# Row scatters of an image paced by the steps of two images, with two buffers of rows used in turn

### Which function is being tuned?

```python
# 1. attention over the pixels of an image, one head of width 16
attn = softmax(q @ k / sqrt(16)); x = gamma * (v @ attn.T) + x
# 2. linear attention with 8 heads on the tokens, residual
t = t + L1_attn(layernorm(t))
# 3. mixture of 8 experts, top 2 by a router, residual
gates, idx = top2(softmax(layernorm(t) @ router_w.T))
t = t + sum_over_2(gates * expert[idx](layernorm(t)))     # silu(h1) * h3, hidden 341
```

### Which lines change?

The rows get two buffers, used in turn by even and odd images, so that DVE waits for the scatters of image i-2 instead of i-1. The 16 scatters of an image no longer go in bursts of 12 and 4: those of images 0 and 1 leave one at each head of the next image (8), one at every second exponential behind it (4), and one at each of the attended tiles 1, 3, 6 and 7 of the image after (4); those of image 2 leave two at each head of image 3. Each is released by a semaphore of that step. The clearing at the start covers both buffers. The buffers `x_hi` and `x_lo` of the experts become parts of `lnT_hi` and `lnT_lo`. The scatters of image 3, in the expert tiles, stay where they are.

```diff
-    SCATTERS_FIRST = 12
...
-        ln2x = sb("ln2x", [P, 2, TILES, XW])
-        ln2 = ln2x[:, 0, :, 0:C]
+        ln2_rows = sb("ln2_rows", [P, 2, 2, TILES, XW])
+
+        def ln2x(i):
+            return ln2_rows[:, i % 2]
+
+        def ln2(i):
+            return ln2_rows[:, i % 2, 0, :, 0:C]
...
-        x_hi = [sb(f"x_hi{b}", [P, P], F32R) for b in range(2)]
-        x_lo = [sb(f"x_lo{b}", [P, P], F32R) for b in range(2)]
+        x_hi, x_lo = ([part[:, b * P:(b + 1) * P] for b in range(2)] for part in (lnT_hi, lnT_lo))
...
             def norm2(i, h):
                 if h == 0:
-                    if i >= 1:
-                        dve.wait_ge(xs_stored[i - 1], 2 * TILES * 16)
+                    if i >= 2:
+                        dve.wait_ge(xs_stored[i - 2], 2 * TILES * 16)
...
-            V.memset(ln2x[:], 0.0).then_inc(consts_made, 1)
+            V.memset(ln2_rows[:], 0.0).then_inc(consts_made, 1)
...
-            def image(i, first=False):
-                for which in range(2):
-                    rstds(i, which)
-                if not first:
-                    scatter_rows(i - 1, range(SCATTERS_FIRST))
+            def image(i):
+                for n, which in ((1, None), (3, 0), (6, 1), (7, None)):
+                    if i >= 2:
+                        pool.wait_ge(den_ready, i * TILES + n + 1)
+                        k = 2 * TILES - 4 + (1, 3, 6, 7).index(n)
+                        scatter_rows(i - 2, range(k, k + 1))
+                    if which is not None:
+                        rstds(i, which)
+                for hd in range(HEADS):
+                    pool.wait_ge(vh_high, i * HEADS + hd + 1)
+                    if i == IMAGES - 1:
+                        scatter_rows(i - 1, range(2 * hd, 2 * hd + 2))
+                    elif i >= 1:
+                        scatter_rows(i - 1, range(hd, hd + 1))
                 rstds(i, 2)
-                if not first:
-                    scatter_rows(i - 1, range(SCATTERS_FIRST, 2 * TILES))
+                if 1 <= i < IMAGES - 1:
+                    for m in range(1, TILES, 2):
+                        pool.wait_ge(S[1].drained, S[1].after(i + 1, "scores", m // 2))
+                        k = HEADS + m // 2
+                        scatter_rows(i - 1, range(k, k + 1))
                 if i < IMAGES - 1:
                     rstds(i, 3)
```

More of the change, by code:

```diff
@@ L513, in turn_ln2 @@
                 pe.wait_ge(uses.drained, uses.before(i, "ln2", h))
-                turn_half(bank, ln2, h).then_inc(uses.filled, 1)
+                turn_half(bank, ln2(i), h).then_inc(uses.filled, 1)
             def route(i, h):
@@ L633, in hidden13 @@
                     for n, (x_part, w_part) in enumerate(((hi, w13_hi), (hi, w13_lo), (lo, w13_hi))):
-                        last = mm(dst, x_part[:], w_part.rearrange("p (e h) -> p e h", h=HID2)[:, bass.ds(e, 1), cols].rearrange("p a h -> p (a h)"), start=(n == 0), stop=(n == 2))
+                        last = mm(dst, x_part, w_part.rearrange("p (e h) -> p e h", h=HID2)[:, bass.ds(e, 1), cols].rearrange("p a h -> p (a h)"), start=(n == 0), stop=(n == 2))
                 last.then_inc(h13_ready, 1)
@@ L784, in copy_ln2 @@
                 act.wait_ge(norm_step, i * NORM_STEPS + LN2_STEP[h])
-                nc.scalar.copy(ln2x[:, 1, 4 * h:4 * h + 4, 0:C], ln2x[:, 0, 4 * h:4 * h + 4, 0:C]).then_inc(ln2_copied, 1)
+                nc.scalar.copy(ln2x(i)[:, 1, 4 * h:4 * h + 4, 0:C], ln2x(i)[:, 0, 4 * h:4 * h + 4, 0:C]).then_inc(ln2_copied, 1)
             def gate_exps(i):
@@ L828, in high_part @@
                 at_least(act, h13_ready, t - 1)
-                nc.scalar.copy(x_hi[k % 2][:], bank_a[1][:, 0:P]).then_inc(x_hi_ready, 1)
+                nc.scalar.copy(x_hi[k % 2], bank_a[1][:, 0:P]).then_inc(x_hi_ready, 1)
             def keep_y(t, k):
@@ L1245, in low_part @@
                 dve.wait_ge(x_hi_ready, t + 1)
-                V.tensor_tensor(x_lo[k % 2][:], bank_a[1][:, 0:P], x_hi[k % 2][:].bitcast(F32), ALU.subtract).then_inc(x_lo_ready, 1)
+                V.tensor_tensor(x_lo[k % 2], bank_a[1][:, 0:P], x_hi[k % 2].bitcast(F32), ALU.subtract).then_inc(x_lo_ready, 1)
             def multiply(t, k):
@@ L1331, in scatter_rows @@
                     G.indirect_dma_start(xs_dram, bass.IndirectOffsetOnAxis(ap=slots[:, i, k:k + 1], axis=0),
-                                         ln2x[:, k // TILES, k % TILES, :], None).then_inc(xs_stored[i], 16)
+                                         ln2x(i)[:, k // TILES, k % TILES, :], None).then_inc(xs_stored[i], 16)
             def place_pad(e):
                 G.indirect_dma_start(xs_dram, bass.IndirectOffsetOnAxis(ap=pad_slots[:, e:e + 1], axis=0), pads[:, e, :], None).then_inc(pads_stored, 16)
-            def image(i, first=False):
-                for which in range(2):
-                    rstds(i, which)
-                if not first:
-                    scatter_rows(i - 1, range(SCATTERS_FIRST))
-                rstds(i, 2)
-                if not first:
-                    scatter_rows(i - 1, range(SCATTERS_FIRST, 2 * TILES))
+            def image(i):
[12 more added lines that the diff above has]
+                        scatter_rows(i - 1, range(hd, hd + 1))
+                rstds(i, 2)
+                if 1 <= i < IMAGES - 1:
[3 more added lines that the diff above has]
+                        scatter_rows(i - 1, range(k, k + 1))
                 if i < IMAGES - 1:
@@ L1356, in _ @@
             pool.wait_ge(pool_made, 4)
-            image(0, first=True)
-            for i in range(1, IMAGES):
+            for i in range(IMAGES):
                 image(i)
```

4 lines of the change are left out of this document (2 added, 2 removed).

### What does the profiler show before the change?

The page is one execution under the profiler, slowest core; times in us unless marked ns, Lnnn a source line. Parts: engine busy times, 40 slices in busy tenths (PEclk is TensorE's granted clock), DMA queues, the critical chain, the costliest instruction groups (busy, mean ns, idle before and its releaser), DMA issues.

```text
span 550.1 us, 9237 instructions
## 1 busy us (share of the span) xinstructions
PE 460.2 (84%) x2929; PEld 397.3 (72%) x2929; DVE 316.8 (58%) x871; ACT 191.7 (35%) x398; POOL 158.7 (29%) x168
## 2 busy tenths in 40 slices
PE   5879999998889988899875847987778689999847
PEld 3449667887657976578864646987677689999747
DVE  3854687467746569455647734656533345555436
ACT  3060534516217243134133403452222234444343
POOL 1000000100623202504107331335666554444500
PEclk9668999998969989879956986988998989999969
DMA  6800100001100002100001001212222222222187
GB/s 195 281 2 0 39 0 2 1 2 38 41 20 11 12 0 83 45 1 21 1 16 63 15 21 40 55 40 65 64 65 68 63 63 60 69 60 70 41 235 229
DMA packets 28869, 30.21 MB, mean 55 GB/s; under 512 B 5074, under 2 KB 24146, under 8 KB 28696
## 3 DMA queue, kind: packets, MB, share of 16 engines
q1 hardware_dynamic: 24248, 20.09, 13.1%
q0 software_dynamic: 4576, 9.53, 5.1%
HBM read 17.44 MB, written 12.16 MB: 54 GB/s over the span
## 4 chain that ended last, share of the span: by engine, by line
PE 61%; DVE 16%; issue 7%; another core or an unknown queue 5%; ACT 5%; DMA 3%; POOL 1%; SPq 1%; DVEq 0%; POOLq 0%; ACTq 0%
PE bank_c L372 25%; PE bank_s L372 19%; PE bank_a L372 9%; DVE row_max_sb L899 3%; PE bank_c L643 3%; DVE values_sb L960 3%; PE bank_a L622 1%; PE bank_c L443 1%; DVE v_ext_sb L892 1%; DMA probs_sb<-xs_dram 1%; ACT probs_sb L744 1%; DMA y_dram<-probs_sb 1%; DVE ln_sb L932 1%; PE bank_a L507 1%
## 5 line engine op out<-in xcount | busy, mean ns | idle before, releaser
L1363 POOL DMA_INDIRECT y_dram<-probs_sb x71 | 68.0, 957 | 83.8 <-ACT probs_sb L835 80.0
L1331 POOL DMA_INDIRECT xs_dram<-ln2x_sb,slots_sb x64 | 64.7, 1011 | 63.9 <-DVE slots_sb L1064 45.6
L1323 POOL TENSOR_TENSOR rstd_sb<-var_eps_sb,minus_half_sb 128x4 f32<-128x4 f32 x16 | 16.4, 1022 | 195.1 <-DVE var_eps_sb L926 195.1
L774 ACT ACTIVATE values_sb<-bank_s,g_head_sb 128x1024 fp32r<-128x1024 f32 x32 | 35.3, 1113 | 90.9 <-PE bank_s L372 59.7
L372 PE MATMUL bank_c<-v_ext_sb,probs_sb 128*128 128x129 f32 x512 | 62.5, 283 | 4.8 <-issue 3.5
L372 PEld LDWEIGHTS bank_c<-v_ext_sb,probs_sb 128*128 128x128 f32 x512 | 60.9, 198 | 6.7 <-issue 6.7
L372 PE MATMUL bank_c<-values_sb,wp_hi_sb 128*128 128x256 f32 x256 | 59.6, 310 | 0.0
L899 DVE TENSOR_REDUCE row_max_sb<-bank_a 128x1 f32<-128x512 f32 x64 | 41.5, 685 | 27.5 <-remote 14.3
L372 PE MATMUL bank_s<-probs_sb,x_hi_sb 128*128 x142 | 53.4, 376 | 2.9 <-issue 1.4
L372 PEld LDWEIGHTS bank_c<-values_sb,wp_hi_sb 128*128 128x128 f32 x256 | 46.9, 211 | 5.7 <-issue 4.7
L372 PE MATMUL bank_s<-probs_sb,x_lo_sb 128*128 x142 | 47.1, 331 | 0.0
(11 more groups left out here) (189 smaller groups left out, 915.8 us busy)
## 6 DMA issues: line engine op xcount, KB each, us to landing
probs_sb<-xs_dram SPq DMA_DIRECT2D x71, 66.0 KB
probs_sb<-y_dram SPq DMA_DIRECT2D x16, 256.0 KB, 5.2
w_rest_sb<-in_w_dram SPq DMA_DIRECT2D x1, 2728.0 KB, 12.6
xc_sb<-in_x_dram SPq DMA_DIRECT2D x4, 512.0 KB, 3.3
y_dram<-probs_sb POOLq DMA_INDIRECT x71
xs_dram<-ln2x_sb,slots_sb POOLq DMA_INDIRECT x64
xs_dram<-pads_sb SPq DMA_DIRECT2D x1, 528.0 KB, 7.4
wq_s_sb<-in_wq_dram SPq DMA_DIRECT2D x1, 512.0 KB, 3.9
```

The costliest lines, as they stand in the source:

```text
L774: nc.scalar.activation(vh_hi[:, hd % RING, :], bank_s[hd % 2][:, :], ACT.Copy, scale=g_head[:, hd:hd + 1]).then_inc(vh_high, 1)
L1323: G.tensor_tensor(rstd[:, tiles], var_eps[:, tiles], minus_half[:, tiles], ALU.pow).then_inc(rstd_ready, 1)
L1331: G.indirect_dma_start(xs_dram, bass.IndirectOffsetOnAxis(ap=slots[:, i, k:k + 1], axis=0), ln2x[:, k // TILES, k % TILES, :], None).then_ ...
L1363: G.indirect_dma_start(y_dram, bass.IndirectOffsetOnAxis(ap=x_rows[k][:, C:C + 1].bitcast(I32), axis=0), y_rows[k], None).then_inc(scatter ...
```

### What were the times without the change?

| | us |
|---|---|
| median of 3 runs | 552.88 |
| lowest and highest | 549.94, 553.61 |
| the profiled execution | 552.03 |
| its span | 550.1 |

### Faster or slower?

Run time went down by 3.2%.

The changed kernel takes 531.66 us (median of 4 runs, 530.39 to 533.4); the kernel before, run beside it, 553.25 (4 runs, 549.94 to 556.89). The ratio is 0.968 (0.963 to 0.9725): 3.2% faster. The prediction was 531.6, with 525 to 547 as its range.

A forecast was written before the change was run, and what follows sets the result against it. PE's signals arrive late where POOL issues scatters without a pause, leaving PE idle and then at a lower clock; image 3's last scatters also delay the expert rows. 552.03 - 14.54 - 6.68 = 530.8, plus 0.85 for the median: 531.6 us, range 525 to 547.

The forecast's parts named there:

- The step of heads in images 1 and 2: Keeping of v to transposes of maxima: 24.10 us each, 0.86 of it set_slots; saves 6.99 and 7.55, together 14.54.
- The exponentials: Behind the heads in images 1 and 2: one scatter in 2.4 us, gain at most 0.2 us each, counted zero.
- The wait of norm2: DVE's 2.32 us idle before norm2 in image 2 goes with two buffers; worth nothing in images 1 and 2.
- What the scatters stand ahead of on POOL, and beside the weighed values: POOL's rstds: zero, up to 1.3 us per image; eight scatters beside weighed values: zero, at most 7.7 us in all.
- The doubled clearing: Setup memset on DVE grows from 1.82 to 3.64 us, ending before PE needs it; free, otherwise 1.8 us.
- The tail: End of image 3: scatters land earlier, so DVE's first low part and the first expert tile come 6.68 us earlier.
- Half of the lateness stays: Heads: scatters still close behind set_slots or in pairs keep half of the 14.54 us; 538.9 us, chance 0.14.
- Not of the bursts: Heads: lateness belongs to that place in the program, so only 6.68 us is won; 546.2 us, chance 0.07.
- The tail gives nothing: End of image 3: a late last scatter behind DVE's second subtraction leaves no gain there; 538.3 us, chance 0.05.
- A scatter holds up DVE: Weighed values: all eight scatters there cost 0.96 us each on the path; 539.3 us, chance 0.04.
- Every scatter makes a signal late: Beside a full PE, burst or not, 48 scatters cost 0.61 us each, 29.3 in all; 561.0 us, chance 0.04.
- the expert stage: Expert tiles: 3.15 us with two scatters a tile, 2.17 with one, taken as the same lateness; to stay unchanged.

The follow-up runs named there:

- e3: Changed kernel, but images 1 and 2 keep bursts of 12 and 4; image 3 has two scatters per head; 538.86 us, ratio 0.990 to the kernel before.
- e2: Changed kernel with images 1 and 2 paced, but image 3 keeping the old bursts of 12 and 4; 538.55 us, ratio 0.985 to the kernel before.
- e1: Changed kernel with its two buffers and moved x_hi and x_lo, but scatters in the old bursts; 545.18 us, ratio 0.995 to the kernel before.
- e12: Changed kernel with DVE's low parts of the first two expert tiles ahead of image 3's second layernorm; 532.80 us, ratio 0.969 to the kernel before.
- e4: Changed kernel, but in images 1 and 2 the 16 scatters leave in groups of four; 528.99 us, ratio 0.968 to the kernel before.
- e8: Changed kernel, but the last eight scatters of images 0 and 1 leave in one row at the first attended tile; 538.96 us, ratio 0.975.
- e11: Changed kernel plus twelve POOL scatters of 16-byte rows behind head 1 in images 1 and 2; 555.47 us, ratio 1.0105 to the kernel before.
- e7: Changed kernel plus twelve POOL computations (powers) in a row behind head 1 in images 1 and 2; 531.95 us, ratio 0.964 to the kernel before.
- e5: Changed kernel, but in images 1 and 2 the 16 scatters leave in two groups of eight; 543.44 us, ratio 0.977 to the kernel before.
- e6: Changed kernel, but with one buffer of rows and two scatters released at each head in images 1 to 3; 539.52 us, ratio 0.978.
- e9: Changed kernel plus twelve plain stores of the same bytes issued by SyncE behind head 1 in images 1 and 2; 532.83 us, ratio 0.963.

### Why was the prediction right, step by step?

The main terms and their reasons held. That the median is hit to a tenth is luck: the span fell by 21.5 us and not by 21.2, 0.70 of it behind the first tile, where nothing was forecast, and the median lies 1.27 above the profiled execution and not 0.85. The gain itself also hangs on the execution from which it was read. Beside the experiments the kernel before took 541.29 to 556.97 us, and the same bursts lost 5.7 us at the heads in e3 (25.36 + 29.00 against 48.64) where 14.5 was read from the profile of before.

- **The step of heads in images 1 and 2.** Predicted 24.10 us, measured 24.26 and 24.25: saved 6.83 and 7.40 where 6.99 and 7.55 stood, 14.23 for 14.54. The 0.86 for set_slots explains most of the excess over image 0; 0.15 more is unexplained. The granted clock is back at 1.00 together with the end of PE's idling. e2 shows the part alone.
- **The exponentials.** Time right, reason wrong. "One in 2.4 us" is not what happens: three stand in a row behind the third rstd. It costs nothing: from the transposes to the first weighed tile it is now 12.38 us (159.94 to 172.32) against 12.72, 0.34 where at most 0.2 was thought possible and zero counted. With the 0.3 of it the first two images come to 14.5 all the same.
- **The wait of norm2** is gone (no wait ahead of L994 in images 1 to 3), and e1 shows that its removal alone is worth nothing that can be told.
- **What the scatters stand ahead of on POOL, and beside the weighed values.** Zero, as taken: the rstds start behind their variances, and between the steps of images 1 and 2 the stretch is 0.35 shorter, not longer.
- **The doubled clearing.** 3.58 us instead of 1.82; PE's first weighed values start at 39.72 instead of 39.66. Free but for the 0.07 that image 1 begins later.
- **The tail.** Predicted 6.68; the mark from the maxima of image 2 gives 6.34, the one from the bias addition 6.95. The last scatter was issued at 303.76 (318.4 - 14.5 = 303.9 forecast), and the one caught by DVE's second subtraction took 3.26 us. DVE's first low part started at 312.08 (326.15 - 14.5 = 311.65), the first tile at 313.70 (313.4). "Is what is late next" is right for the queue and too narrow for the instruction, as e12 shows.
- **The rivals.** Half of the lateness stays: no, since four in a row are harmless (e4). Not of the bursts: refuted by e8 and e11. The tail gives nothing: refuted by e3. A scatter holds up DVE: the stretch with them is no longer than before; where two collide it is the scatter that is held. The other order occurs once in the changed kernel: a scatter from 297.67 to 298.62 is still running when the second subtraction starts at 298.37, and that one takes its 2.99 us all the same. It covers only the scatter's last quarter of a microsecond. Every scatter makes a signal late: refuted by e2 and e4, whose scatters in images 1 and 2 all lie beside a full PE.

The explanation was weaker than the number. The prediction said that signals are late where scatters come "without a pause", and took the expert stage as a second case. Rows of three to seven without a pause cost the steps nothing, here at the heads (four), at the exponentials (three) and in image 3 (six from 275.32 to 282.87), and in e7 (seven, five of them within the step). A signal due near the end of a short row can be late too, by 0.36 us after four (PE ends at 214.46, DVE starts at 214.81) and 1.3 after seven, where it does not lengthen the step but may be a part of what e7 loses behind it (13.47 and 12.88 us to the first weighed tile against 12.38). It takes about eight indirect transfers in a row to lose time at the heads, and even then image 3 is an exception: in e2 its burst of twelve is back, and no head value is late. Whether that is because image 3 has no scores beside its heads wasn't tried. The slow expert tiles with two scatters each are still there, with their unnamed waits of ACT; whether their cause is the same stays open. So does the mechanism in the chip.

No version tried beats the changed kernel for certain: e4, with one wait for four scatters, has the lowest median (528.99), and its ratio of 0.968 is the same.

### What carries over to other kernels?

When an engine waits for a sender that the profile cannot name, compare the time at which the named producer ended its work with the time at which the waiter started, and look at what else ran in a long unbroken row at that moment, however low its share. Do so where the profile names the sender, too: it still did at 1.1 us. Indirect transfers from POOL are better issued in groups of at most four beside a full PE, with a pause between, than all at once; a second buffer is worth having where it lets them be spread, not for the wait that it removes. And a wait taken away at the head of an in-order queue only uncovers what stands behind it in the same queue: list everything the next engine needs from there, small clearings included.

### What did the runs show of the hardware that was not expected?

- With eight or more indirect transfers in a row on POOL (0.96 us and a gap of 0.30 each) signals of PE arrive late beside the heads and the weighed values: 6.7 us in the case above. Many of them arrive 1.4 to 1.6 us after the row's end (e5 and e6, both images). With rows of 16 bytes it is the same; with twelve plain transfers issued by POOL (0.54 us each) no head value or row maximum waits for an unnamed sender.
- The same program loses different amounts in different executions and images: twelve in a row gave steps of 25.36 (e3, image 1), 29.00, 29.07, 31.17, 31.73 and 32.97 us (the last with a fall of the clock that began ahead of the row). The kernel before spreads over 7 us in its runs beside the changed one, which spreads over 3.
- PE's clock can fall with no idling in sight and no scatter: image 0's step took 26.74 us in e4 and 25.07 in e9, against 23.33, with the same instructions. In e4 it ran at 0.50 for the first 10.20 us, PE being busy for 9.80 of them and for 6.32 of the 6.40 us before. The window of the step and that of its slow part:

```profile
68.40:95.05 26.65, 25.93 (x106) 17.51 (x105) 19.34 (x30) 7.91 (x8) 0.00 (x0) 0.81 0.00 1
68.40:78.60 10.20, 9.80 (x23) 6.02 (x21) 7.28 (x9) 3.61 (x4) 0.00 (x0) 0.50 0.00 0
```

- A scatter that starts beside DVE's subtraction of two operands of 2728 columns (2.99 us) takes 3.26, 3.52 or 3.71 us instead of 0.96, and ends 0.83 or 0.84 after it: one case in the kernel before, two in the changed one (287.49 and 298.93).
